# Recurrence with four states at a time on 32x32 array tiles and a third of each step's sum formed in PSUM by TensorE

## The diff under test

y is computed on 32x32 array tiles. `diagC` holds 32-wide diagonals (made by GpSimd in two instructions, where ScalarE made 65), and `py` takes four banks, one for each group of 32 channels; 16 small matmuls handle four states, and 16 such rounds make a chunk's y. The rounds are handed out among the steps u = 1 to 10 of the next chunk. The output of y is four times as wide (y of the four channel groups side by side), and `gate` and `woT` are laid out four times to match; the gate is copied by 16 DMAs while the first chunk runs, and waited for at chunk 1. VectorE adds x*B for parts 0 and 1 only, in place in `zp`; for part 2 it leaves h*A in `zp[2]`, and TensorE adds x*B onto it with an identity matrix, 160 columns a step. ScalarE's tanh of part 2 then waits for TensorE. The parts are 176, 176 and 160 columns instead of 168, 168 and 176. The separate bank `gp` is gone. The projection is four matmuls and a bias matmul, at u = 13 and 14. In the attention of the second layer one semaphore is shared by two loads.

```
-PARTED = [(NS * j // 3 * NB, NS * (j + 1) // 3 * NB) for j in range(3)]
+PARTED = [(0, 22 * NB), (22 * NB, 44 * NB), (44 * NB, NS * NB)]
 NPT = len(PARTED)
+FED = 2
+TILE = 32
+QUADS = P // TILE
...
+            for c in range(QUADS):
+                sp.dma_start(scan["woT"][TILE * c:TILE * (c + 1), :, :],
+                             d["w_outT"].rearrange("(r i) e -> i r e", i=TILE)).then_inc(w_in, 16)
+            sp.wait_ge(id_ready, 5)
+            sp.dma_start(scan["bo"][0:1, :], d["b_out"]).then_inc(w_in, 16)
+
+        ALL_W = 16 * (8 + QUADS)
...
+            small = [P, NS, TILE]
+            nc.gpsimd.tensor_tensor(scan["diagC"][:, 0:NS, :], csum[:, :].unsqueeze(2).to_broadcast(small),
+                                    eye[:, :].unsqueeze(1).to_broadcast(small), ALU.mult).then_inc(id_ready, 1)
...
-            def diagonals(lo, hi):
-
-                for s in range(lo, hi):
-                    A.activation(scan["diagC"][:, s, :], ident[:, :], ACT.Copy, scale=csum[:, s:s + 1])
...
-        yg = sb("yg", [P, P])
-        upd = sb("upd", [P, 2, P])
+        yg = sb("yg", [P, QUADS, P])
+        upd = sb("upd", [P, P])
         nought = sb("nought", [P, P])
+        gate4 = sb("gate4", [P, QUADS, NC * P])
         zp = [ctx.enter_context(nc.psum_tensor(f"zp{i}", [P, 512], F32)) for i in range(len(PARTED))]
-        py = [ctx.enter_context(nc.psum_tensor(f"py{i}", [P, 512], F32)) for i in range(2)]
-        po = ctx.enter_context(nc.psum_tensor("po", [P, 512], F32))
+        py = ctx.enter_context(nc.psum_tensor("py", [P, QUADS, 512], F32))
+        po = py[:, 0, P:2 * P]
         Ap = ctx.enter_context(nc.psum_tensor("Ap", [P, 512], F32))
-        g = ctx.enter_context(nc.psum_tensor("gp", [P, 512], F32))
...
+        AT = {u: (2, 2, 2, 1, 2, 1, 2, 1, 2, 1)[u - 1] for u in range(1, 11)}
...
-            sp.wait_ge(nought_set, 1)
+            for c in range(QUADS):
+                for r in range(QUADS):
+                    sp.dma_start(gate4[TILE * c:TILE * (c + 1), r, :], gate[TILE * r:TILE * (r + 1), :])\
+                      .then_inc(copied, 16)
+            sp.wait_ge(copied, GATES)
+            sp.wait_ge(v_chain, 1)
             for s in range(PARTS):
                 sp.dma_start(hs[s].rearrange("(n p) e -> p n e", p=P),
-                             nought[:, :].unsqueeze(1).to_broadcast([P, RB * HALVES, P])).then_inc(hs_zeroed, 16)
-            sp.wait_ge(hs_zeroed, 16 * PARTS)
+                             nought[:, :].unsqueeze(1).to_broadcast([P, RB * HALVES, P])).then_inc(copied, 16)
+            sp.wait_ge(copied, GATES + 16 * PARTS)
...
-                gs = gate[:, bass.ds(c * P, P)] if not isinstance(c, int) else gate[:, c * P:(c + 1) * P]
-                v.tensor_tensor(yg[:, :], py[par][:, 0:P], gs, ALU.mult).then_inc(yg_ready, 1)
+                gs = gate4[:, :, bass.ds(c * P, P)] if not isinstance(c, int) else gate4[:, :, c * P:(c + 1) * P]
+                v.tensor_tensor(yg[:, :, :], py[:, :, 0:P], gs, ALU.mult).then_inc(yg_ready, 1)
...
-                        v.tensor_tensor(g[:, lo:hi], prev[:, lo:hi], Ap[:, lo:hi], ALU.mult).then_inc(decayed, 1)
+                        v.tensor_tensor(zp[j][:, 0:hi - lo], prev[:, lo:hi], Ap[:, lo:hi], ALU.mult)\
+                         .then_inc(decayed_fed if j == FED else decayed, 1)
 
                     def feed(j):
                         lo, hi = PARTED[j]
-                        dve.wait_ge(decayed, NPT * step + j + 1)
-                        v.tensor_tensor(zp[j][:, 0:hi - lo], g[:, lo:hi], xb[:, par, u, lo:hi], ALU.add)\
+                        dve.wait_ge(decayed, OWN * step + j + 1)
+                        v.tensor_tensor(zp[j][:, 0:hi - lo], zp[j][:, 0:hi - lo], xb[:, par, u, lo:hi], ALU.add)\
                          .then_inc(z_ready, 1)
-
 
                     decay(0)
                     decay(1)
+                    if u % XB_STEPS == 0:
+                        dve.wait_ge(xb_ready, U // XB_STEPS * c + u // XB_STEPS + 1)
                     feed(0)
-                    decay(2)
                     feed(1)
-                    feed(2)
+                    decay(FED)
...
+                        if j == FED:
+                            act.wait_ge(z_fed, step + 2)
+                        else:
+                            act.wait_ge(z_ready, OWN * step + j + 1)
+                        if u == 0 and j == 0 and isinstance(c, int) and c == 1:
+                            act.wait_ge(copied, GATES)
...
+            def chunk_complete(c):
+
+                pe.wait_ge(h_done, NPT * U * (c + 1))
+                pe.wait_ge(xc_ready, c + 1)
+                if not (isinstance(c, int) and c == 0):
+                    pe.wait_ge(upd_ready, c)
+
+            def own_input(c, par):
+
+                for r in range(QUADS):
+                    rows = slice(TILE * r, TILE * (r + 1))
+                    last = mm(py[0:TILE, r, 0:P], diagC[rows, NS, :], xc[rows, par, :], start=True, stop=False)
+                last.then_inc(xc_used, 1)
+
+            def states(c, par, k):
+
+                for q in range(QUADS):
+                    s = QUADS * k + q
+                    for r in range(QUADS):
+                        rows = slice(TILE * r, TILE * (r + 1))
+                        last = mm(py[TILE * q:TILE * (q + 1), r, 0:P], diagC[rows, s, :],
+                                  hist[rows, par, :, s * NB:(s + 1) * NB],
+                                  start=(k == 0 and q > 0), stop=(k == ROUNDS - 1))
+                if k == ROUNDS - 1:
+                    last.then_inc(y_ready, 1)
+
+            def project(c, rs):
+
+                if rs[0] == 0:
+                    pe.wait_ge(yg_ready, c + 1)
+                for r in rs:
+                    mm(po, yg[:, r, :], woT[:, r, :], start=(r == 0), stop=False)
+                if rs[-1] == QUADS - 1:
+                    mm(po, ones[:, :], bo[:, :], start=False, stop=True).then_inc(out_ready, 1)
+
             def body(c, par, first):
-                pe.wait_ge(h_done, NPT * U * (c + 1))
-
-                mm(py[par][:, 0:P], diagC[:, NS, :], xp_chunk(c), start=True, stop=False)
-                for s in range(NS):
-                    last = mm(py[par][:, 0:P], diagC[:, s, :], hist[:, par, :, s * NB:(s + 1) * NB],
-                              start=False, stop=(s == NS - 1))
-                last.then_inc(y_ready, 1)
-                pe.wait_ge(yg_ready, c + 1)
-                if not first:
-                    pe.wait_ge(upd_ready, c)
-                mm(po[:, 0:P], yg[:, :], woT[:, :], start=True, stop=False)
-                mm(po[:, 0:P], ones[0:1, :], bo[:, :], start=False, stop=True).then_inc(out_ready, 1)
-
+                k = 0
+                for u in range(U):
+                    if u % XB_STEPS == 0:
+                        pe.wait_ge(xb_ready, U // XB_STEPS * c + u // XB_STEPS + 1)
+                    if u == 1 and not first:
+                        chunk_complete(c - 1)
+                    pe.wait_ge(decayed_fed, c * U + u + 1)
+                    mm(zp[FED][:, 0:HI - LO], keep["ident"][:, :], xb[:, par, u, LO:HI], start=False, stop=True,
+                       skip_group_check=True).then_inc(z_fed, 1)
+                    if first:
+                        continue
+                    if u == 1:
+                        own_input(c - 1, 1 - par)
+                    for _ in range(AT.get(u, 0)):
+                        states(c - 1, 1 - par, k)
+                        k += 1
+                    if u == OUT_AT + 1:
+                        project(c - 1, (0, 1))
+                    if u == OUT_AT + 2:
+                        project(c - 1, (2, 3))
+
+            mm(zp[FED][:, 0:HI - LO], keep["ident"][:, :], hist[:, 1, U - 1, LO:HI], start=True, stop=True)\
+                .then_inc(z_fed, 1)
             chunks(pe, body, 2)
+            chunk_complete(NC - 1)
+            own_input(NC - 1, 1)
+            for k in range(ROUNDS):
+                states(NC - 1, 1, k)
+            project(NC - 1, (0, 1, 2, 3))
```

More of the change, by code:

```diff
@@ L116, in prologue @@
         cm = sb("cm", [P, NS])
-        am = sb("am", [P, NS])
         csum = sb("csum", [P, NS])
+        eye = sb("eye", [P, TILE])
         h = sb("h0", [P, NC, P])
@@ L135, in prologue @@
         proj_sb, gate_sb, gate_used, csum_ps = sem("proj_sb"), sem("gate_sb"), sem("gate_used"), sem("csum_ps")
-        w_scaled, csum_sb, scan_set = sem("w_scaled"), sem("csum_sb"), sem("scan_set")
+        w_scaled, csum_sb = sem("w_scaled"), sem("csum_sb")
         roots = Roots(sem("var_ready0"), sem("root_ready0"))
@@ L149, in _ @@
             for dst, src in ((winT[:, :], d["w_inT"]), (binc[:, :], d["b_in"]), (gn[:, :], d["g_norm"]),
-                             (am[:, :], d["A"]), (scan["Bm"][:, :], d["Bm"]),
-                             (scan["Dv"][:, :], d["Dv"]), (scan["woT"][:, :], d["w_outT"]),
-                             (scan["bo"][:, :], d["b_out"]),
```

(104 more changed lines are left out.)

## The program it belongs to

```
def step(h, xt):
    h = jnp.tanh(h * A + xt[:, :, None] * Bm)
    y = h @ c_sum + Dv * xt
    return (h, y)
h_last, ys = jax.lax.scan(step, h0, jnp.swapaxes(x_proj, 0, 1))
out = jnp.swapaxes(ys, 0, 1)
out = out * jax.nn.silu(gate)
out = jnp.einsum('bld,ed->ble', out, w_out) + b_out
out = jnp.repeat(out, 2, axis=1)[:, :L]
```

## The kernel as it stood

| | |
|---|---|
| time before, median of 3 runs | 1723.4 us (1720.51 to 1726.09) |
| the profiled execution | span 1716.5 us, beside the 1723.4 us above; no separate time of it is listed |
| recurrence, first decay on VectorE to last sum (timeline) | 53.64 to 445.1 us, 256 steps |
| VectorE products L403, 768 | mean 328 ns |
| VectorE sums L408, 768 | mean 332 ns |
| ScalarE tanh L442, 768 | mean 313 ns, idle before them 171.5 us, of it 170.9 waiting for L408 |
| TensorE matmuls for y L495, 2048 | mean 293 ns, busy 257.8 us |
| VectorE busy in 100 to 445.3 us | 332.07 of 345.3 us, TensorE 253.21, ScalarE 196.21, GpSimd 212.28 |
| granted TensorE clock in 53.6:78, 78:100, 100:445.3 us | 0.50, 0.89, 0.84 of full |
| last matmul for y of the last chunk ends at | 462.1 us |

### Profiler output for the unedited kernel

The page is one execution under the profiler, slowest core; times in us unless marked ns, Lnnn a source line. Parts: engine busy times, 40 slices in busy tenths (PEclk is TensorE's granted clock), DMA queues, the critical chain, the costliest instruction groups (busy, mean ns, idle before and its releaser), DMA issues. The chain is left out here.

```text
span 1716.5 us, 41766 instructions
## 1 busy us (share of the span) xinstructions
PE 1439.5 (84%) x15026; PEld 980.3 (57%) x15026; DVE 1324.3 (77%) x3652; ACT 952.4 (55%) x2207; POOL 588.5 (34%) x578
## 2 busy tenths in 40 slices
PE   4277877776799579999999999999999985889991
PEld 2266766676764235555555555555555545568870
DVE  6899999999879946666676766666676668749886
ACT  7655555555421326666666666666666654337660
POOL 0876765674103324212222211112222003373445
PEclk7688888888879789999999999999999996879995
DMA  2400000000000011211111111111111000128862
GB/s 75 141 2 1 1 1 1 1 1 1 13 1 1 19 19 29 33 31 31 32 30 31 30 25 26 28 31 32 31 31 31 5 14 9 49 82 247 248 165 90
DMA packets 150357, 71.53 MB, mean 42 GB/s; under 512 B 95234, under 2 KB 135700, under 8 KB 150164
## 3 DMA queue, kind: packets, MB, share of 16 engines
q1 hardware_dynamic: 143316, 60.42, 15.9%
q0 software_dynamic: 4096, 8.40, 1.7%
q10 hardware_dynamic: 2752, 0.26, 0.1%
HBM read 38.11 MB, written 18.35 MB: 33 GB/s over the span
## 5 line engine op out<-in xcount | busy, mean ns | idle before, releaser
L1402 DVE TENSOR_REDUCE ntop<-score 128x1 f32<-128x512 f32 x512 | 317.9, 683 | 252.3 <-PE score L1281 252.3
L1359 ACT ACTIVATE prob<-score,ntop 128x512 f32<-128x512 f32 x512 | 317.5, 687 | 269.3 <-DVE ntop L1402 269.3
L442 ACT ACTIVATE hist<-zp 128x168 f32<-128x168 f32 (+1 forms) x768 | 224.0, 313 | 171.5 <-DVE zp L408 170.9
L1317 PE MATMUL turned<-ident,prob 128*128 128x128 f32 x2048 | 268.5, 280 | 1.8 <-DVE probT L1343 1.8
L495 PEld LDWEIGHTS py<-hist,diagC 128*128 128x128 f32 x2048 | 258.1, 211 | 0.0
L495 PE MATMUL py<-hist,diagC 128*128 128x128 f32 x2048 | 257.8, 293 | 0.0
L1281 PE MATMUL score<-ks,qs 64*128 64x512 f32 x1024 | 255.6, 618 | 0.0
L1317 PEld LDWEIGHTS turned<-ident,prob 128*128 128x128 f32 x2048 | 218.9, 141 | 49.2 <-issue 28.1
L463 POOL TENSOR_TENSOR xb<-xc,Bm 128x1024 f32<-128x1024 f32 x128 | 244.7, 1948 | 1.3
L403 DVE TENSOR_TENSOR gp<-hist,Ap 128x168 f32<-128x168 f32 (+1 forms) x768 | 229.5, 328 | 14.8 <-POOL xb L463 14.8
L408 DVE TENSOR_TENSOR zp<-gp,xb 128x168 f32<-128x168 f32 (+1 forms) x768 | 232.8, 332 | 0.0
(11 more groups left out here) (310 smaller groups left out, 1605.2 us busy)
## 6 DMA issues: line engine op xcount, KB each, us to landing
w<-in_ew SPq DMA_DIRECT2D x46, 320.0 KB, 3.4
tb<-in_table SPq DMA_DIRECT2D x64, 127.1 KB
sorted_h<-nought SPq DMA_DIRECT2D x2, 2944.0 KB, 17.2
xs<-sorted_h SPq DMA_DIRECT2D x46, 128.0 KB, 3.7
sorted_y<-ysb SPq DMA_DIRECT2D x46, 128.0 KB, 3.6
ks<-k_sb SPq DMA_DIRECT2D x32, 128.0 KB
key_q<-q_sb SPq DMA_DIRECT2D x248, 8.0 KB
rel_q<-q_sb SPq DMA_DIRECT2D x248, 8.0 KB
```

The source lines that it names most:

```text
L442: nc.scalar.activation(hist[:, par, u, lo:hi], zp[j][:, 0:hi - lo], ACT.Tanh)\
L1317: last = nc.tensor.transpose(turned_ps[BANK[e]][:, j * P:(j + 1) * P], prob[G % 2][e][:, j * P:(j + 1) * P], ident[:, :])
L1359: nc.scalar.activation(prob[G % 2][e][:, :], score_ps[r][:, :], ACT.Exp, bias=ntop[:, G % 2, e:e + 1]).then_inc(prob_ready, 1)
L1402: v.tensor_reduce(ntop[:, G % 2, e:e + 1], score_ps[r][:, :], AX.X, ALU.max, negate=True)\
```

## A guess before measuring

The chain of part 2 through TensorE was taken to bound each step, with the clock deciding. Terms summed to about -14 us, -18 with the waits for x*B, giving 1705 us, range 1680 to 1765.

## Measured

New time over old: 1.027, so slower.

The changed kernel takes 1767.01 us, the median of five runs (1764.42 to 1781.33), against 1723.4 us before (five runs, 1719.32 to 1728.36): a ratio of 1.027, 95% interval 1.025 to 1.029, so 2.7% slower. The profiled execution took 1781.33 us with a span of 1779.5 us; it had the lowest granted clock of the five (0.867, the others 0.876 to 0.881), so its parts are some 14 us longer than those of the median.

The account below looks back on a forecast made before the run.

Parts of the forecast that it names:

- VectorE bounds the recurrence before, and loses a sixth of its work: Recurrence: VectorE busy 332.07 of 345.3 us; of six instructions a step (1.46 us) five are left, about 1.23 us.
- the price of the chain: Part 2's sum through TensorE, with decay, tanh and handovers: 1.32 us a step at full clock, 1.67 us at half.
- the rounds of tiles should fit into the gaps: TensorE's matmuls for y between the steps' feeds: a round estimated at perhaps 0.4 us, from attention's 1.14 us.
- the share of steps at full clock: Recurrence: 190 steps at full clock, -0.14 us each, give -27 us; 50 at half clock give +10 us.
- The rival that was named: Clock at half throughout: 256 steps at 1.67 us or a little more, about 1770 us; slower overall had chance 0.30.
- short, narrow matmuls leave the clock low: TensorE's clock had stayed at 0.50 with such matmuls although busy throughout; fewest columns in first chunk and steps 11 to 16.
- The four-fold gating: Wider gating of y in the recurrence: about +0.4 us a chunk, +5 us in the sum.
- The first chunk: First chunk of the recurrence, where TensorE holds fewest columns: +3 us.
- The start: Ahead of the recurrence: diagonals gone from ScalarE give about 3 us; the gate's copies may cost 2 us.
- The waits for x*B: The chunk's waits for x*B in the recurrence may go too, moving the sum from about -14 to -18 us.
- The end behind the last chunk: Behind the last chunk: y takes some 8 us less on TensorE, of which VectorE's norm leaves about 4.

## Looking back

### Why the prediction was wrong

The forecast was 1705 us, faster with a chance of 0.60; the kernel took 1767.0 us, 43.6 us slower.

**The main cause.** The change puts one matmul of TensorE into the chain of every one of 256 dependent steps, and TensorE could keep neither its clock nor its instruction supply there. With the sum of part 2 put back on VectorE the kernel took 1732.5 us, so 34.5 of the 43.6 us hang on that matmul. The clock alone is enough to make the feed lose. With the clock held up and the loop short enough (ten of 16 rounds of tiles, so that 24 of the 64 states are left out of y, and two matmuls added in the first chunk's steps and in three others of each chunk that have no round) the kernel took 1686.5 us. The same without the added matmuls took 1761.0 us: only the clock was lost, 0.52 in the middle of the recurrence. That the clock is not all is seen too: with the same added matmuls in the changed kernel itself, all 16 rounds kept, the clock rose to 0.83, about the 0.84 of before, and the kernel still took 1774.8 us. How much of that is the supply of instructions is less sure, as no run with the feed lost the supply alone. The kernel of 1686.5 us with 800 tiny instructions more in a turn of the loop took 1780.0 us, but its clock fell as well, from 0.94 to 0.70.

How the losses share the changed kernel's time is an estimate from its own steps. Its recurrence is 92 us longer than that of the kernel of 1686.5 us. 120 steps at half clock at 0.36 us each are 43 us; doubled rounds, 35 at full clock at 0.17 us and 34 at half at 0.63, are 27 us; eight pauses without a releaser are 21 us. The steps on a border of the clock, and what the shorter kernel lost itself, are left out. So the clock is the largest part, and it makes the doubled rounds dearer too.

**Right: VectorE bounds the recurrence before, and loses a sixth of its work.** Of its 1,536 products and sums 1,280 are left. It was busy for 286.8 of 300 us before and 233.2 after, which is also because the steps are longer, and the wait moved to the tanh of part 2, 253.2 us behind the new matmul.

**Right: the price of the chain.** The forecast had 1.32 us a step at full clock and 1.67 us at half; measured were 1.30 and 1.66 us in steps with one round of tiles or none, against 1.45 us before. The matmul's 0.55 and 0.90 us were 0.54 and 0.90.

**Wrong: "the rounds of tiles should fit into the gaps".** A round is the 16 small matmuls for four states. One round does fit: 0.50 us where 0.4 was estimated, and the step stays at 1.30 us. But six steps of each chunk have two, which hold up the next step's matmul: 1.47 us at full clock, no gain left, and 2.29 us at half. The estimate was never doubled. And a round is 64 instructions (32 matmuls, 32 weight loads). Sixteen of them make a turn of the loop, which is two chunks, 2,248 instructions long. A loop of 1,528 was not fetched again; this one was in each turn, 80 packets of 16 KB where there had been 4, and TensorE stood still for 2.6 to 3.3 us at each of six loop turns. This term was missing altogether. On the chain it costs; with the sum back on VectorE a loop of 2,128 instructions was refetched as well (79 packets), with pauses up to 3.9 us, and a plain step stayed at 1.46 us. The Trainium skill, "Runtime: NRT & Kernel Launch", section "Instruction fetch mechanics", gives TensorE room for 2,048 instructions, refilled in blocks of 256; the lengths on either side, 1,528 and 2,128, agree with it. The same section calls the cost of crossing a block mostly hidden; the trace differs: in the changed kernel with matmuls added against the falling clock TensorE stood still for 3.0 us at a loop turn, with VectorE, ScalarE and the whole step waiting.

**Wrong: the share of steps at full clock.** The sum had 190 steps at full clock and 50 at half behind the first chunk. The profile has 102 and 105 there, and 32 on a border. The rival that was named, half clock throughout at about 1770 us, came near in time, yet not in its way, which is luck: about half of the steps ran at half clock, and doubled rounds and pauses made up the rest. The reading that short, narrow matmuls leave the clock low was in the forecast; it was given too small a share. The Trainium skill, "TensorE: Matmul & The Clock Gate", section "Part 1: The HAM clock gate", ties the clock to how busy TensorE has been. The busy time in the profile is no such measure: with ten rounds of tiles a chunk and nothing added TensorE was busy for 251.4 of 300 us at a clock of 0.52, before for 220.9 us at 0.84.

**Small terms.** The four-fold gating cost 0.40 us a chunk with the sum back on VectorE, as forecast. The first chunk took 27.0 us instead of 23.3, where 3 us more were forecast. The start came 4.0 us earlier (3 forecast, less 2 for copies). The waits for x*B were given some 4 us. More went: the five stalls at VectorE's loop turns that the profile puts down to x*B fell from 13.2 us to 1.1. The end behind the last chunk gained 1.1 us, not 4: the last y still took 13.3 us (16.2 before), because TensorE got its instructions in portions, as the changed kernel's timeline shows:

```profile
509.20 1.90 PE L535 MATMUL py<-hist,diagC 32*32 32x128 f32 x128 [1.85 <-issue]
...
512.67 1.91 PE L535 MATMUL py<-hist,diagC 32*32 32x128 f32 x128 [1.57 <-issue]
...
516.41 0.98 PE L535 MATMUL py<-hist,diagC 32*32 32x128 f32 x54 [1.84 <-issue]
```

Each portion of 128 matmul and 128 weight-load instructions is used up in 1.9 us, and the next one comes 1.6 to 1.9 us later.

### What to carry to other kernels

Before a matmul goes into a chain of dependent steps, price the chain at both clocks, and ask what keeps the clock up in the thinnest stretch: here, with ten rounds of tiles a chunk, two useless matmuls in each step of the first chunk and in three steps of the others were worth 74.5 us. Count TensorE's instructions in a turn of a loop, four for each f32 matmul: a turn that went from 1,528 to 2,328 by tiny matmuls cost 93.5 us, the fall of the clock included, and it shows as packets on the instruction queue and as idle time without a releaser. Where TensorE is off the chain, the same refetching cost little: with the sum back on VectorE some 5 us, in the first y. The other engines' loops have such packets too: VectorE's five stalls of some 2.6 us at its loop turns went when it lost one product or sum in six, though no run shows that the fetching is the reason. Array tiles save array time, but they multiply instructions, and work that shares an in-order queue with the chain must fit into its gap in each step, not on average.

### What the hardware showed that was not expected

- A loop of 1,528 TensorE instructions a turn ran with 10 instruction packets over the whole recurrence, loops of 2,128, 2,248 and 2,328 with 79, 80 and 81.
- With six VectorE instructions a step there were 28 and 27 packets on the other instruction queue in 100:400 us and stalls of 13.2 and 12.6 us at five of VectorE's loop turns; with five there were 7 packets and 1.1 us.
- A pause in the supply can be paid twice: behind one of 3.0 us the next matmul ran at half clock (0.90 us instead of 0.54). The mean clock in 100:400 us fell from 0.94 to 0.70 when 800 tiny instructions made the loop outgrow its room; how much of that the pauses did was not separated.
- 64 tile instructions (16 f32 matmuls of 32x32 by 128 columns, with their weight loads) took 0.50 us at full clock and 0.73 us at half.
- Cutting the tile matmuls from 128 to 8 columns did not speed anything up: the clock stood at 0.63 although TensorE was busy for 260.0 of 300 us, and the kernel took 1788.2 us.
